# A fused MLP pipeline: copy the dense result to SBUF, square it and scale it there

**Profiler page.** The page is one execution under the profiler, slowest core; times in us unless marked ns, Lnnn a source line. Parts: engine busy times, 40 slices in busy tenths (PEclk is TensorE's granted clock), DMA queues, the critical chain, the costliest instruction groups (busy, mean ns, idle before and its releaser), DMA issues. The chain is left out here.

```text
span 3062.8 us, 54181 instructions
## 1 busy us (share of the span) xinstructions
PE 2541.7 (83%) x14441; PEld 2012.6 (66%) x14442; DVE 1745.5 (57%) x4741; ACT 1119.4 (37%) x2283; POOL 912.7 (30%) x1109
## 2 busy tenths in 40 slices
PE   4996699958887887619999999985787766999996
PEld 2975599946776666507767676752676555777773
DVE  6785366635566666635555555549898653333335
ACT  2264233314444444313333333331675122333332
POOL 0043111133335555552222222220234561222220
PEclk6996799978888888759999999995898558999995
DMA  4973200059411111131111111115001311111104
GB/s 139 307 207 106 74 14 13 13 165 307 141 29 40 40 40 50 49 115 46 48 46 46 46 46 48 47 50 166 7 1 39 125 55 38 37 37 36 37 30 143
DMA packets 203196, 231.70 MB, mean 76 GB/s; under 512 B 18589, under 2 KB 186303, under 8 KB 202331
## 3 DMA queue, kind: packets, MB, share of 16 engines
q1 hardware_dynamic: 180540, 184.73, 20.9%
q0 software_dynamic: 21888, 44.97, 4.3%
q10 hardware_dynamic: 640, 0.39, 0.1%
HBM read 86.24 MB, written 143.36 MB: 75 GB/s over the span
## 5 line engine op out<-in xcount | busy, mean ns | idle before, releaser
L1369 PE MATMUL x0hps<-big,x0xT 96*128 (+1 forms) x1280 | 475.6, 493 | 0.0
L1340 POOL DMA_INDIRECT expert_out<-x0y,x0at x160 | 155.5, 972 | 492.8 <-issue 274.2
L1369 PEld LDWEIGHTS x0hps<-big,x0xT 96*128 96x128 f32 (+1 forms) x1280 | 218.8, 191 | 94.0 <-issue 2.0
L908 PE MATMUL d0y<-mlp_w,big 128*128 128x128 f32 x1296 | 240.3, 331 | 0.0
L1228 POOL TENSOR_TENSOR d0rs<-d0ss,half 128x12 f32<-128x12 f32 x72 | 164.6, 2285 | 239.3 <-DVE d0ss L1056 238.0
L1369 PE MATMUL x1hps<-w,x1xT 97*128 (+1 forms) x640 | 234.7, 489 | 0.0
L1064 DVE TENSOR_TENSOR d0z<-d0y,d0rs 128x768 f32<-128x768 f32 x108 | 103.4, 957 | 220.3 <-POOL d0rs L1228 219.1
L908 PEld LDWEIGHTS d0y<-mlp_w,big 128*128 128x128 f32 x1296 | 193.1, 224 | 44.6 <-issue 44.6
L1443 DVE TENSOR_SCALAR region<-x0hps 128x384 f32<-128x384 f32 x160 | 89.2, 557 | 202.5 <-PE x0hps L1369 202.5
L993 ACT ACTIVATE d0sq<-d0y 128x384 f32<-128x384 f32 x216 | 106.2, 492 | 241.0 <-PE d0y L908 238.4
L1389 PEld LDWEIGHTS x0yps<-w,big 128*128 128x128 f32 x960 | 164.4, 189 | 44.2 <-issue 1.8
(11 more groups left out here) (405 smaller groups left out, 5423.5 us busy)
## 6 DMA issues: line engine op xcount, KB each, us to landing
slot_rows<-empty SPq DMA_DIRECT2D x111, 772.0 KB, 10.3
x0xin<-slot_rows SPq DMA_DIRECT2D x160, 96.5 KB, 1.9
w<-in_w SPq DMA_DIRECT2D x3, 4608.0 KB, 13.6
ga0g<-expert_out SPq DMA_DIRECT2D x36, 384.0 KB, 3.6
big<-in_w SPq DMA_DIRECT2D x16, 576.0 KB, 4.3
x1xin<-slot_rows SPq DMA_DIRECT2D x80, 96.5 KB, 1.9
ga1g<-expert_out SPq DMA_DIRECT2D x36, 192.0 KB, 3.0
h<-h_in SPq DMA_DIRECT2D x1, 3456.0 KB, 9.6
```

Source lines behind the costliest of these rows:

```text
L908: mm = pe.matmul(y[:, q % 2, a, k * P:(k + 1) * P], src(i, 3 * a + k), m.mlp_w[:, mlps[n], :], start=False, stop=(k == 2))
L1340: pool.indirect_dma_start(out=m.ys, out_offset=bass.IndirectOffsetOnAxis(ap=at[:, s:s + 1], axis=0), in_=y[:, s % 2, :], in_offset=None).t ...
L1369: mm = pe.matmul(hps[:, s, half, 0:HW], xT[0:r, s, k, :], w1[0:r, e, k, half * HW:(half + 1) * HW], start=(k == 0), stop=(k == 1))
```

**Starting point.**

| what | value |
|---|---|
| median of 3 runs | 3064.44 us (3063.74 to 3065.3) |
| the profiled execution's own time | 3064.61 us |
| its span | 3062.8 us |
| TensorE busy, share of the span | 83% |
| VectorE busy | 57% |
| ScalarE busy | 37% |
| GpSimd busy | 30% |
| first and last multiplication into `z` (L1064) | 686.4 and 1268.9 us |
| between 1000 and 1100 us: TensorE, VectorE, ScalarE, GpSimd busy | 80.62, 62.60, 44.27, 54.32 us |
| one square of 128x384 (L993), and one copy of 128x768 for sending (L1013), on ScalarE | 0.492 and 0.83 us |
| the same six matmuls of a dense half (L908) at 1039.37 and at 1044.96 us | 0.94 and 1.65 us |
| granted TensorE clock between 1000 and 1100 us | 0.83 |

**Reference program.**

```python
def _ln(x, g, b):
    mu = jnp.mean(x, axis=-1, keepdims=True)
    var = jnp.mean(jnp.square(x - mu), axis=-1, keepdims=True)
    return (x - mu) * jax.lax.rsqrt(var + LN_EPS) * g + b

def _mlp(x, W, b, g, be):
    return jax.nn.gelu(_ln(x @ W + b, g, be), approximate=False)
...
for i in reversed(range(STAGES)):        # STAGES = 3
    out = _mlp(out, exp_W[i], exp_b[i], exp_g[i], exp_be[i])
out = out.transpose(0, 2, 1, 3).reshape(b, n, H * D)
return out @ Wo + bo
```

**Change tried.** ScalarE first copies each half of `y` into `z` and signals each copy; TensorE's product `q` waits for the copy of that half of `q-2` instead of for the scaled `z`. ScalarE then squares all 768 columns of `z` at once. VectorE multiplies `z` in place. The wait for a free `z` buffer moves from VectorE to ScalarE's copy.

```diff
@@ TensorE, dense @@
                         if q >= 2:
-                            pe.wait_ge(z_ok, q - 1)
+                            pe.wait_ge(yc_ok, 2 * q + a - 3)
@@ ScalarE, square @@
                     q = dense_at[n, i]
+                    if q >= 4:
+                        act.wait_ge(tp_ok, 2 * turn_at[item[q - 4]] + 2)
+                    for a in range(2):
+                        act.wait_ge(mm_ok, 2 * q + a + 1)
+                        act.activation(z[:, q % 4, 3 * a:3 * a + 3].rearrange("p b n -> p (b n)"), y[:, q % 2, a, 0:384],
+                                       ACT.Copy).then_inc(yc_ok, 1)
                     if q >= 2:
                         act.wait_ge(ss_ok, q - 1)
-                    for a in range(2):
-                        act.wait_ge(mm_ok, 2 * q + a + 1)
-                        act.activation(sq[:, q % 2, 6 * a:6 * a + 6, 0:HD], y[:, q % 2, a, 0:384].rearrange("p (h d) -> p h d", d=HD),
-                                       ACT.Square).then_inc(sq_ok, 1)
+                    act.wait_ge(yc_ok, 2 * q + 2)
+                    act.activation(sq[:, q % 2, :, 0:HD], z[:, q % 4].rearrange("p b (e d) -> p (b e) d", d=HD),
+                                   ACT.Square).then_inc(sq_ok, 1)
@@ VectorE, normalise @@
-                    dve.wait_ge(sq_ok, 2 * q + 2)
+                    dve.wait_ge(sq_ok, q + 1)
...
-                    if q >= 4:
-                        dve.wait_ge(tp_ok, 2 * turn_at[item[q - 4]] + 2)
-                    dve.tensor_tensor(z[:, q % 4].rearrange("p (a b) (e d) -> p a (b e) d", a=2, d=HD),
-                                      y[:, q % 2, :, 0:384].rearrange("p a (h d) -> p a h d", d=HD),
-                                      rs[:, q % 4, :].rearrange("p (a h) -> p a h", a=2).unsqueeze(3).to_broadcast([P, 2, 6, HD]),
+                    heads = z[:, q % 4].rearrange("p b (e d) -> p (b e) d", d=HD)
+                    dve.tensor_tensor(heads, heads, rs[:, q % 4, :].unsqueeze(2).to_broadcast([P, NH, HD]),
                                       ALU.mult).then_inc(z_ok, 1)
```

More of the change, by code:

```diff
@@ L869, in dispatch @@
         cps = gps[:, 0, :] if nm else m.psum(c, tag + "cps", [P, 512])[:]
-        (mm_ok, sq_ok, ss_ok, rs_ok, z_ok, tp_ok, g_ok, w_in, g_in, r_in, hb_ok, p_mm, add_ok, bn_ok, mv_ok, st_ok, norm_ok, t_ok,
+        (mm_ok, yc_ok, sq_ok, ss_ok, rs_ok, z_ok, tp_ok, g_ok, w_in, g_in, r_in, hb_ok, p_mm, add_ok, bn_ok, mv_ok, st_ok, norm_ok, t_ok,
          hx_ok, gt_mm, tT_ok, gd_mm, lg_ok, step, sel_ok, pre_mm, rb_ok, slot_ok, rep_ok, pl_ok, table_ok, sub_ok, exp_ok, rstd_ok, eps_ok) = m.sems(
-            c, tag, "mm_ok sq_ok ss_ok rs_ok z_ok tp_ok g_ok w_in g_in r_in hb_ok p_mm add_ok bn_ok mv_ok st_ok norm_ok t_ok "
+            c, tag, "mm_ok yc_ok sq_ok ss_ok rs_ok z_ok tp_ok g_ok w_in g_in r_in hb_ok p_mm add_ok bn_ok mv_ok st_ok norm_ok t_ok "
             "hx_ok gt_mm tT_ok gd_mm lg_ok step sel_ok pre_mm rb_ok slot_ok rep_ok pl_ok table_ok sub_ok exp_ok rstd_ok eps_ok")
```

**Outcome.** New time over old: 1.017, so slower.

The changed kernel takes 3113.95 us (median of 4 runs, 3111.94 to 3123.28), the kernel before 3064.09 us. The ratio is 1.017 with a 95% interval of 1.0148 to 1.0192: 50 us slower. The profiled execution took 3123.28 us, with a span of 3121.1 us.

A forecast was written before the change was run, and what follows sets the result against it. It took VectorE, not TensorE, to set the pace in the fused MLP and dispatch stage. The terms gave 3064 + 19 + 5 - 9 = 3079 us, leaned 5 us lower to 3074 us, range 3054 to 3100.

The forecast's parts named there:

- VectorE sets the pace, and TensorE's wait for the scaled tile is slack: Fused MLP and dispatch stage, 750 to 1260 us: VectorE sets the pace; TensorE's 51.5 us of waiting is mostly slack.
- VectorE's multiplication costs the same from either memory, so VectorE loses nothing: VectorE's 128x384 operations in the fused stage: 558 and 557 ns from the two memories, so no loss.
- ScalarE's single square of 768: ScalarE, fused stage: one 768-wide square of about 0.83 us; with two copies, the sum's input comes 0.9 us later.
- The copy waits for transposes that TensorE runs behind the product itself: ScalarE's copy waits for transposes of four products earlier, which for two of three products TensorE runs after that product.
- TensorE's gap moves ahead of the first transposes, and the slow clock then falls on the middle product: Idle time moves from before the third product; slower middle matmuls and transposes: 2.4 us late, less 1.0 free, is 1.4.
- The 1.0 us is free in every tile: GpSimd, busy sending, begins the middle product's power 0.8 us after the reduction ends, so about 1.0 us lateness is free.
- the lateness comes in half of 27 ordinary tiles, 19 us: Fused stage: 1.4 us lost on the middle product in half of 27 ordinary tiles, 19 us in all.
- Nine counting tiles: Nine counting tiles of the fused stage lose 0.6 us each, 5 us in all.
- Minus 9 us for the old waits for squares: VectorE's old waits for squares, 9.2 us between 750 and 1260 us: at most 9 us of them go.
- 5 us more since the slow stretch may end sooner: Lean of 5 us below the sum of 3079, to 3074, because TensorE's slow stretch may end sooner.

**Why the prediction was wrong.**

The change put ScalarE's copy of the dense result, and with it the copy's wait for a free buffer, ahead of the sum of squares that VectorE, the engine that sets the pace, needs next. TensorE's half-speed matmuls after its idle gap made that wait longer still. That made the kernel 50 us slower (3113.95 us for 3064.09); I had said 3074, within 3054 to 3100. With the squares taken first and the copies behind them the kernel took 3075.36 us.

- *VectorE sets the pace, and TensorE's wait for the scaled tile is slack.* Right. TensorE's wait only moved from the dense product to the transposes (61.0 us in the stretch from 750 to 1260 us). With five buffers, putting TensorE's old wait back changed the time from 3083.24 to 3086.24 us.
- *VectorE's multiplication costs the same from either memory, so VectorE loses nothing.* Right for its own time: 958 ns in place, 957 ns out of PSUM. ScalarE's single square of 768 took 0.84 us, as reckoned (0.83). But the multiplication in place holds up GpSimd's sending of rows when the two overlap: such a sending took 1.48 us in one traced step, for 1.05 before. That is worth some 5 to 6 us of the stage, and the sum had no term for it.
- *The copy waits for transposes that TensorE runs behind the product itself.* Right, and a large part of the loss. A fifth buffer, which lets the copy go ahead of those transposes, brought 3083.24 us, with VectorE's wait for squares over the execution down from 83.7 to 33.8 us.
- *TensorE's gap moves ahead of the first transposes, and the slow clock then falls on the middle product, that of the second MLP: 2.4 us late, 1.0 of it free, 1.4 lost.* Right in mechanism, and in size for one step: the traced reduction waited 2.18 us, GpSimd 1.13 us, and the step from tile to tile took 16.92 us for 15.58. The granted clock between 1042 and 1046 us was 0.50, the lower level of 1.2 GHz. With extra matmuls in the gap it stayed at full clock in the step traced, and the kernel took 3081.70 us. The Trainium skill, "TensorE: Matmul & The Clock Gate", section "HAM oscillation — how this bites in real kernels", describes such a cycle of waits that slow the work after each of them. This trace agrees that it comes back in step after step; here the wait is made by a semaphore, not by a transfer, and is 2.06 us, shorter than the 3 to 5 us of the page's example.
- *The 1.0 us is free in every tile, and the lateness comes in half of 27 ordinary tiles, 19 us.* This step failed. The free 1.0 us was read in one step, in which GpSimd is busy sending rows and begins its power late anyway. It sends nothing before 906.6 us. In the first 45 of 108 multiplications GpSimd itself waits for the middle product's sum of squares (1.94 us for one such product before, 4.58 after the change), that slack is not there, eleven steps in a row of 12.5 to 15.6 us became 16.9 to 17.4 us, and 30.7 of the stage's 54.1 us are lost. Behind that, up to the last two steps, the ordinary ones lost 0.23 to 1.84 us, 1.04 on average, for the 0.7 that half of 1.4 makes; the half itself had no row behind it.
- *Nine counting tiles, where the experts of four tiles are chosen, lose 0.6 us each.* About right in size: the traced one lost 0.47. Only six of the nine fall before the last multiplication into `z`.
- *Minus 9 us for the old waits for squares, and 5 us more since the slow stretch may end sooner.* Wrong both. Those waits grew from 9.2 to 51.5 us between 750 and 1260 us, for what is put ahead of the squares cannot shorten a wait for them. The 5 us had no row behind it. The same sum without the half and these two credits gives 3064 + 38 + 5 = 3107 us, but that would have been luck: 1.4 us is too much for the steps with sending and too little for those without.

That what stands ahead of the squares and not ScalarE's amount of work is the main cause is shown by one kernel: squares taken straight from the dense result, the two copies and their wait for a buffer behind them, four buffers kept, and TensorE released by the copies as in the changed kernel. ScalarE then works 0.14 us longer per product, yet the kernel took 3075.36 us (ratio 1.0031), and the stage 584.9 us for 582.5 before and 636.6 after the change. Five buffers together with matmuls in the gap came to 3073.37 us and 584.7 us.

Open: in these last two kernels the stage accounts for 2 us and the medians for 8 to 10. Their profiled executions were 7 and 2.5 us quicker than their medians, and the rest stays open. That the scaling in place holds up GpSimd is read from the timelines; no run takes it away alone. No kernel was faster than the one before.

**What to carry to other kernels.**

A copy that frees a producer's buffer early belongs behind whatever the pacing engine waits for from the same source, and its own wait for a destination buffer must not stand ahead of that. Before a wait on a slack engine is taken away, draw where its gap moves: the gap takes the slow clock with it, and the matmuls that follow may be the ones the pacing engine waits for. If the mechanism returns in every step of a loop, price it in every step, and look for the slack that you grant it in each part of the loop: what is free while another engine is busy is not free before that engine's work begins.

**What the runs showed of the hardware that was not expected.**

A TensorE gap of 2.06 us, behind a stretch at full clock, was followed by about 0.4 us of matmuls at full clock (0.60 granted between 1040.5 and 1041.0 us, when the transposes had begun at 1040.21) and then by nearly 7 us at half (until about 1047.4: 0.57 granted between 1047.0 and 1047.5 us). The windows of the kernel after (us from the start; the granted clock is the last but two):

```profile
1036.00:1039.00 3.00, 2.15 (x17) 1.76 (x16) 2.62 (x13) 2.78 (x6) 1.91 (x2) 1.00 0.17 58
1042.00:1046.00 4.00, 4.00 (x17) 3.44 (x18) 1.58 (x3) 0.13 (x1) 2.68 (x3) 0.50 0.00 0
...
1050.00:1055.00 5.00, 5.00 (x35) 4.28 (x33) 2.81 (x8) 4.46 (x9) 4.50 (x3) 1.00 0.37 88
```

TensorE is busy for all of the 4.00 us at 0.50. So the slow clock hit work that was already running without a gap, and the price of the wait was paid after it. And matmuls whose result nobody reads, which held the transposes back by 1.9 us in the step traced, still made the kernel 32 us faster.

ScalarE's copy and square of 128x384 out of PSUM take the same 0.49 us. The Trainium skill, "ScalarE: Activation LUTs", section "Step-by-step: what each stage is for", says that the cost per element does not depend on the function; the trace agrees for these two.

GpSimd's sendings of rows that start while VectorE multiplies `z` took 1.04 to 1.05 us in nearly all cases when the multiplication read the dense result from PSUM, and 1.46 to 1.72 us when it read its copy from SBUF, in the changed kernel as in the one with squares first; they end some 0.9 us after the multiplication. Nearly all other sendings took 0.96 to 1.04 us in these kernels. Over all 144 sendings of these rows the mean went from 1009 to 1168 ns. VectorE's multiplication shows nothing of it, with 957 and 958 ns.
